# Copying the rounded half of a looked-up table into PSUM for seven of eleven tables instead of all

### Which function is being tuned?

```python
e = stack([tbl_f[ids[:, f]] for f in range(26)], axis=1)      # 512 x 26 x 128
combined = concatenate([dense_features[:, None, :], e], axis=1)
interactions = einsum('bfd,bgd->bfg', combined, combined)
z = concatenate([dense_features, interactions[:, IU0, IU1]], axis=1)   # pairs above the diagonal
h = concatenate([z, dense_features], axis=1)                  # 512 x 607
h = maximum(h @ W_top1 + b_top1, 0)                           # 512
h = maximum(h @ W_top2 + b_top2, 0)                           # 256
y = h @ W_top3                                                # 512 x 1
```

### What was edited?

For tables 0, 1, 2, 4, 6, 8 and 10 nothing changes. For tables 3, 5, 7 and 9 the two matmuls with the identity are not issued, and VectorE's subtraction takes its second input from `table_hi` in SBUF, after ScalarE's rounding.

```diff
+    COPIED = [i for i in range(NS) if i < 2 or i % 2 == 0]
+
+    def copies_done(i, k=KS - 1):
+
+        return parts_done(i, k) if i == 0 else 1 + len([n for n in COPIED if n <= i])
...
             def split(i, ks):
 
-                dve.wait_ge(hi_copied, parts_done(i, ks.start))
-                nc.vector.tensor_tensor(table_lo[i % 2][:, ks, :], table[:, i % RAW, ks, :],
-                                        both[:, ks, :], ALU.subtract).then_inc(lo_done, 1)
+                if i in COPIED:
+                    dve.wait_ge(hi_copied, copies_done(i, ks.start))
+                    rounded = both[:, ks, :]
+                else:
+                    dve.wait_ge(hi_done, parts_done(i, ks.start))
+                    rounded = table_hi[i % 2][:, ks, :].bitcast(fp32)
+                nc.vector.tensor_tensor(table_lo[i % 2][:, ks, :], table[:, i % RAW, ks, :], rounded, ALU.subtract).then_inc(lo_done, 1)
...
                 for ks in K_GROUPS[i]:
-                    if ks[0] == COPY_BEFORE[i] and i < NS - 1:
+                    if ks[0] == COPY_BEFORE[i] and i + 1 in COPIED:
                         copy_hi(i + 1, parts(i + 1)[0])
```

### What did one profiled run look like?

The page is one execution under the profiler, slowest core; times in us unless marked ns, Lnnn a source line. Parts: engine busy times, 40 slices in busy tenths (PEclk is TensorE's granted clock), DMA queues, the critical chain, the costliest instruction groups (busy, mean ns, idle before and its releaser), DMA issues.

```text
span 107.2 us, 2811 instructions
## 1 busy us (share of the span) xinstructions
PE 96.9 (90%) x1069; PEld 80.0 (75%) x1069; DVE 62.9 (59%) x142; ACT 53.5 (50%) x83; POOL 63.5 (59%) x69
## 2 busy tenths in 40 slices
PE   5959799999999999999999998399999999994890
PEld 2338588888887678888887996299889988992870
DVE  4399999799898978979834234313045147223022
ACT  4077767797979979797755400503021225120020
POOL 3777787777777778777777777777777000020000
PEclk9999999999999999999999999958999999999999
DMA  1999698867684685844446559989469312211000
GB/s 35 226 359 384 186 333 288 194 231 250 180 296 146 267 255 154 220 135 147 145 133 157 154 148 226 220 160 185 102 145 176 91 52 52 76 27 25 0 0 1
DMA packets 20700, 17.59 MB, mean 164 GB/s; under 512 B 14296, under 2 KB 15658, under 8 KB 20688
## 3 DMA queue, kind: packets, MB, share of 16 engines
q1 hardware_dynamic: 7892, 11.75, 36.0%
q0 software_dynamic: 1952, 3.95, 13.1%
q10 hardware_dynamic: 10844, 1.72, 9.4%
HBM read 15.71 MB, written 1.70 MB: 162 GB/s over the span
## 4 chain that ended last, share of the span: by engine, by line
PE 59%; DMA 18%; SPq 7%; ACT 6%; DVE 3%; ACTq 3%; issue 2%; DVEq 0%
PE gram L668 32%; DMA pairs_scratch<-products 5%; PE gram L762 5%; PE turned L682 5%; PE mlp L649 5%; PE mlp L747 5%; SPq L267 4%; DMA table<-in_table_rows 4%; DMA pair_rows<-pairs_scratch 4%; PE gram L702 3%; DMA pair_rows<-last_scratch 3%; ACTq L248 3%; ACT table_hi L409 2%; PE gram L747 2%; PE gram L716 2%
## 5 line engine op out<-in xcount | busy, mean ns | idle before, releaser
L384 POOL DMA_INDIRECT rows<-in_every_table,ids x45 | 47.8, 1063 | 14.6 <-issue 13.4
L668 PE MATMUL gram<-select,table_hi 128*128 128x512 f32 x88 | 34.5, 401 | 0.0
L668 PE MATMUL gram<-select,table_lo 128*128 128x512 f32 x88 | 33.8, 394 | 0.6 <-DVE table_lo L529 0.6
L523 DVE TENSOR_SCALAR select<-ids_rep,row_id 128x512 fp32r<-128x512 int32 x77 | 32.2, 486 | 1.6 <-DMA ids_rep<-in_ids_select 1.6
L668 PEld LDWEIGHTS gram<-select,table_lo 128*128 128x128 f32 x88 | 16.5, 188 | 4.4 <-DVE table_lo L529 1.1
L668 PEld LDWEIGHTS gram<-select,table_hi 128*128 128x128 f32 x88 | 16.5, 188 | 3.5
L435 ACT COPY feats<-gram 128x512 f32<-128x512 f32 (+1 forms) x12 | 13.5, 1143 | 9.6 <-PE gram L668 9.6
L390 POOL DMA_INDIRECT rows<-in_every_table,ids_every x15 | 14.2, 946 | 4.6 <-issue 4.6
L529 DVE TENSOR_TENSOR table_lo<-table,mlp 128x1024 fp32r<-128x1024 f32 (+1 forms) x12 | 13.6, 1132 | 4.7 <-PE mlp L649 4.5
L409 ACT CAST table_hi<-table 128x1024 fp32r<-128x1024 f32 (+1 forms) x12 | 12.3, 1021 | 4.4 <-DMA table<-in_table_rows 4.3
L702 PE MATMUL gram<-feats 128*54 128x54 f32 x384 | 11.8, 230 | 0.9 <-ACT feats L292 0.9
(11 more groups left out here) (55 smaller groups left out, 78.3 us busy)
## 6 DMA issues: line engine op xcount, KB each, us to landing
table<-in_table_rows SPq DMA_DIRECT2D x10, 512.0 KB, 5.6
ids_rep<-in_ids_select SPq DMA_DIRECT2D x11, 256.0 KB, 4.6
pairs_scratch<-products ACTq DMA_DIRECT2D x12, 108.0 KB
w1p<-in_w_pairs SPq DMA_DIRECT2D x3, 252.0 KB
rows<-in_every_table,ids POOLq DMA_INDIRECT x45, 4.6
table<-in_table_rows SPq DMA_DIRECT2D x2, 256.0 KB, 4.2
w1d<-in_w_dense SPq DMA_DIRECT2D x2, 256.0 KB, 2.7
w<-in_w SPq DMA_DIRECT2D x2, 256.0 KB
```

Of the source, the lines that this page charges most:

```text
L384: pool.indirect_dma_start(rows[:, c % 2, n, :], None, every_table, bass.IndirectOffsetOnAxis(ids[:, col:col + 1], 0), element_offset=first ...
L523: nc.vector.tensor_scalar(select[i % 2][:, k, :], ids_rep[:, i % RAW, :], row_id[:, k:k + 1], None, ALU.is_equal).then_inc(select_done, 1)
L668: op = nc.tensor.matmul(looked_up_place(i), part[i % 2][:, k, :], select[i % 2][:, k, :], start=(part is table_hi and k == ks[0] == 0), st ...
```

### What were the times without the change?

| | before |
|---|---|
| median of 3 runs | 109.0 us (108.91 to 109.08) |
| the profiled execution's own time | 109.04 us |
| span in its profile | 107.2 us |
| mean granted TensorE clock | 0.984 |
| TensorE matmuls busy | 96.9 us, 90% |
| VectorE, ScalarE, GpSimd busy | 62.9, 53.5, 63.5 us |

### What was expected?

Gathered rows, issued at GpSimd's own pace, were taken to bound the kernel behind the look-ups: 2 us gained, about 2 given back, 0.3 kept, so 109.0 - 0.3 = 108.7 us, range 107.9 to 109.4.

### What happened to the run time?

The changed kernel takes 114.67 us (median of 4 runs, 112.88 to 116.48) against 109.03 us before (108.91 to 109.08). The profiled execution took 112.88 us, with a span of 111.1 us and a mean clock of 0.985.

What follows compares the result with a forecast made beforehand.

Steps and rivals of the forecast that it cites:

- The look-ups end about 2 us earlier: In the look-ups, eight of 22 copying matmuls go: at most 2.7 us at 0.34 us each, about 2 us after overlap.
- Behind the look-ups the gathered rows set the time: Right behind the look-ups, TensorE's lead meets GpSimd's gathers; about 2 us are given back in waiting for rows.
- GpSimd issues at a pace of its own, and a subtraction with both inputs in SBUF costs it nothing: In the look-ups, VectorE's moved operand should not slow gathers; a similar addition at 68.57 took 0.69 us while GpSimd kept pace.
- The path to a slower kernel: More TensorE idling ahead of 128 matmuls taking 4.99 us could lengthen the slow-clock stretch by some 0.6 us; slower: chance 0.18.
- The third chunk's dot products: Behind the 45th gather's transpose, they start at 69.16 us; the 128 matmuls took 4.99 us, longer than at full clock.
- Only the wait grows, and that point stays at 69.2 us: The third chunk's dot products stay near 69.2 us, held by the 45th gather issued at 63.16; TensorE only waits longer.
- a wait of 0.3 us in the first layer: The first chunk's products leave somewhat earlier, ending the first layer's 0.3 us wait for them; the only gain kept.

### Why was the prediction wrong: GpSimd's pace was not its own?

The main cause: the change removed 1.6 us from the look-ups but lengthened GpSimd's 45 gather issues from 47.8 to 52.1 us, and TensorE waits for these gathers right behind the look-ups. The first dot products, which stand behind transposes of these rows, started 3.5 us later and took 1.1 us longer at a lower clock. The profiled run grew from 109.04 to 112.88 us.

- **The look-ups end about 2 us earlier.** The mechanism held, and the size was a little less: TensorE was free at 55.69 us instead of 57.32, 1.6 us.
- **Behind the look-ups the gathered rows set the time.** Right, and it is why the kernel became slower. With eight of the 60 gathers replaced by plain loads of another queue, the changed kernel took 105.44 us and the one before 108.48 us: with rows on time the change is worth 1.4 us in the means of the runs within 1.5% of each kernel's shortest, and 2.4 us in the profiled runs.
- **GpSimd issues at a pace of its own, and a subtraction with both inputs in SBUF costs it nothing.** This is the step that failed: the cost of the moved operand to GpSimd was put at nothing, and so was any change in GpSimd's pace, where the gathers took 4.3 us more. It was read from one addition with two SBUF inputs at 68.57 to 69.26 us, while GpSimd's issues stayed at 0.95 us. But one issue had started at 68.16, ahead of it, and the next started at 69.42, behind it. Added subtractions placed among the issues showed that, with no selection near, only an issue that starts while one runs is held: it ended 0.81 to 0.82 us after the subtraction did, having taken 1.12 to 1.77 us instead of 0.94. So that row could not have shown the cost. In the changed kernel selections run right up to the subtraction, and an issue already caught by the last of them was held until 0.92 us after the subtraction, 2.41 us in all. The issues of 1.2 to 1.3 us in the look-ups of the kernel before, against 0.94 us where no selections run, were the warning that was passed over.
- **The parts of it.** With all copies kept and only the four operands moved to SBUF, the issues took 2.0 us more and the kernel was 1.4% slower (0.3 to 2.5%). With the copies gone and the operands still in PSUM, the issues also took 2.0 us more, but the time was the same within its interval (0.4% slower, -0.8 to 1.6%). Together, as in the change, they are 4.3 us and 4.0% (3.1 to 4.9%), so the time lost is more than the sum of the parts. With the copies of nine tables gone and the operands in PSUM, the part without a second SBUF input became plain too: 4.4% slower (3.2 to 5.6%). There an issue took 2.91 us, held until seven selections in a row had ended.
- **The path to a slower kernel was named as the clock, to 109.5 us.** The clock did fall to 0.5 after TensorE's wait, and made the first dot products 1.1 us longer (4.49 against 3.41), on top of their start 3.5 us late (62.15 against 58.70). The third chunk's dot products, which the prediction named, took 3.5 us instead of 4.99, and the mean clock of the profiled run was as before (0.985 against 0.984). So the clock is a part of the loss on the path through the first dot products, behind the late rows, and not the whole. The moved second operand was dismissed instead of being priced as the rival.
- **Only the wait grows, and that point stays at 69.2 us.** It moved to 73.06 us, 3.9 us later, as the last gather that it needs was issued 4.2 us later. The chain that ended last ran not through that point but through the first chunk's products. They were expected to leave earlier and to end a wait of 0.3 us in the first layer; they reached it 4.1 us later (81.25 against 77.11), and that wait grew to 1.9 us.

The changed kernel also varies more (112.88 to 116.48 us). The mean clock was 0.985 in the shortest run and 0.954 to 0.955 in the other three. With 10 us to spare for the gathers the spread was 105.21 to 105.95. That fits waits that lower the clock in some runs and not in others, but it is not shown, as only the shortest run has a trace. Why one issue is caught by a run of selections and another is not stays open as well.

### What carries over to other kernels?

Moving VectorE's second operand from PSUM to SBUF is not free where GpSimd issues gathers: compare the durations of GpSimd's issues where VectorE reads two SBUF tensors with those where it does not, and look at issues that start inside. An engine whose data the busiest one already waits for, if only for 1.1 us as here, belongs in the sum: here 1.6 us saved on TensorE was outweighed by 4.3 us added to issues whose data it needs next. Taking some of its work away in both versions tells quickly whether a change is bad in itself or only starves that engine. It is also worth looking at what stands behind the waiting work: the first dot products waited here for transposes of rows that they do not use, because of TensorE's order alone. Moving them ahead was not tried.

### What did the runs show of the hardware that was not expected?

- A gather's issue that starts inside a VectorE subtraction with both inputs in SBUF ends 0.81 to 0.82 us after it, whatever was left of it, where no selections followed, and 0.90 to 0.92 us after it where selections followed. In the densest case, with nine such tables, one was held on through seven selections behind the subtraction, for 4.00 us. The subtraction itself takes as long with either input, 1.21 to 1.23 us.
- Seven selections in a row can hold an issue to their end (2.91 us), although in the kernel before none of the issues beside them took over 1.31 us.
